# Layer 0 attention: score sums in six SBUF buffers instead of the PSUM bank, and a shifted order of transposes, value products and row writes

**Profiler page.** How to read it: one execution, slowest core, us unless ns; L and a number is a source line. 1 busy time by engine, 2 the same in 40 slices (tenths; PEclk the granted TensorE clock), 3 DMA queues, 4 the chain that set the end, 5 groups by cost and what they waited for, 6 DMA issues and landing times.

```text
span 2035.1 us, 38986 instructions
## 1 busy us (share of the span) xinstructions
PE 1877.4 (92%) x13494; PEld 1471.1 (72%) x13494; DVE 1516.0 (74%) x3871; ACT 1475.8 (73%) x2979; POOL 1198.9 (59%) x1027
## 2 busy tenths in 40 slices
PE   4999999999999996889988999999999888889998
PEld 3677777777777773555777878888887666668797
DVE  7677777777787874473488888888889777754686
ACT  6788888888888885344466677777776677775675
POOL 3888989898888883365354555555556444447200
PEclk7999999999999998699999999999999899999999
DMA  6998888898888882101000000000010000012001
GB/s 189 311 286 271 271 283 269 284 282 265 285 261 279 274 260 83 53 1 41 1 6 1 1 1 1 1 1 1 1 33 1 1 1 1 1 47 79 12 1 42
DMA packets 140361, 228.03 MB, mean 112 GB/s; under 512 B 14918, under 2 KB 96966, under 8 KB 139654
## 3 DMA queue, kind: packets, MB, share of 16 engines
q1 hardware_dynamic: 139222, 220.57, 34.4%
q10 hardware_dynamic: 944, 4.98, 0.6%
HBM read 140.17 MB, written 85.33 MB: 111 GB/s over the span
## 4 chain that ended last, share of the span: by engine, by line
PE 42%; DVE 7%; ACT 6%; POOL 2%; issue 2%; DVEq 0%; ACTq 0%; POOLq 0%
PE PS L157 10%; PE PS L339 8%; PE PS L161 8%; PE PS L163 8%; PE PS L162 8%; ACT AR L167 4%; ACT L167 2%; DVE AR L185 1%; DVE DR L181 1%; ACT PT L171 1%; DVE PT L181 1%; POOL AR L176 1%; DVE AR L176 1%; DVE AR L193 1%; POOL X L181 0%
## 5 line engine op out<-in xcount | busy, mean ns | idle before, releaser
L167 ACT ACTIVATE AR<-PS,AR 128x512 f32<-128x512 f32 x1024 | 704.5, 695 | 162.3 <-PE PS L339 68.1
L339 PE MATMUL PS<-ident,AR 128*128 128x128 f32 x3816 | 581.2, 277 | 31.3 <-DVE PT L181 18.1
L339 PEld LDWEIGHTS PS<-ident,AR 128*128 128x128 f32 x3816 | 444.8, 142 | 124.8 <-issue 42.9
L157 PE MATMUL PS<-AR 128*128 128x128 bf16 (+7 forms) x4126 | 472.4, 357 | 35.4 <-DVE AR L1402 13.8
L181 POOL TENSOR_TENSOR AR<-AR 128x512 f32<-128x512 f32 (+7 forms) x325 | 386.0, 1201 | 186.9 <-DVE AR L181 69.3
L207 DVE CUSTOM_DVE_ANT_0 PS<-PS,AR 128x512 f32<-128x512 f32 x512 | 353.4, 695 | 166.5 <-PE PS L587 161.2
L176 POOL TENSOR_SCALAR AR<-AR 128x512 f32<-128x512 f32 (+1 forms) x146 | 252.0, 1727 | 267.8 <-DVE AR L1806 200.0
L157 PEld LDWEIGHTS PS<-AR 128*128 128x128 bf16 (+4 forms) x4126 | 297.8, 131 | 138.1 <-issue 90.2
L171 ACT ACTIVATE AR<-PS 128x512 f32<-128x512 f32 (+3 forms) x596 | 356.0, 599 | 49.3 <-PE PS L157 25.8
L193 DVE TENSOR_REDUCE AR<-PS 128x1 f32<-128x512 f32 x384 | 263.9, 688 | 82.4 <-PE PS L163 75.7
L171 ACT ACTIVATE PT<-PS 128x512 fp32r<-128x512 f32 x320 | 191.5, 599 | 163.2 <-PE PS L339 129.1
(11 more groups left out here) (177 smaller groups left out, 3069.4 us busy)
## 6 DMA issues: line engine op xcount, KB each, us to landing
XN<-scr SPq DMA_DIRECT2D x85, 768.0 KB, 5.5
scr<-AR SPq DMA_DIRECT2D x134, 256.0 KB, 3.2
AR<-scr SPq DMA_DIRECT2D x43, 768.0 KB, 5.5
scr<-AR SPq DMA_DIRECT2D x244, 128.0 KB, 2.5
AR<-qsc SPq DMA_DIRECT2D x96, 192.0 KB
qsc<-AR SPq DMA_DIRECT2D x16, 384.0 KB, 3.8
qsc<-AR SPq DMA_DIRECT2D x16, 256.0 KB, 3.4
AR<-in_wgu SPq DMA_DIRECT2D x16, 256.0 KB, 3.0
```

The lines of the kernel that those rows point to most:

```text
L157: return pe.e.matmul(out, lhsT, rhs, start=start, stop=stop)
L167: return ac.e.activation(out, in_, func, bias=bias, scale=scale, accum_out=accum)
L339: return pe.e.transpose(out, in_, ident[0:k, 0:k])
```

**Starting point.**

- median of 3 runs: 2034.37 us (2033.54 to 2036.16)
- the profiled execution: 2036.92 us
- its span in the trace: 2035.1 us
- granted TensorE clock, mean: 0.967
- busy: PE, DVE, ACT, POOL: 92%, 74%, 73%, 59% of the span

**Reference program.**

```python
scores = jnp.einsum('bhqd,bhkd->bhqk', q, k) / scale
rel = build_relative_position(S, S, BUCKETS, MAX_REL)
pos_k = (rel_embeddings @ Wk + bk).reshape(2 * ATT_SPAN, nH, d)
pos_k = jnp.transpose(pos_k, (1, 0, 2))
c2p_att = jnp.einsum('bhqd,hpd->bhqp', q, pos_k)
c2p = jnp.take_along_axis(c2p_att, c2p_pos, axis=-1)
p2c_att = jnp.einsum('bhkd,hpd->bhkp', k, pos_k)
p2c = jnp.swapaxes(jnp.take_along_axis(p2c_att, p2c_pos, axis=-1), -1, -2)
scores = scores + (c2p + p2c) / scale
probs = jax.nn.softmax(scores, axis=-1)
ctx = jnp.einsum('bhqk,bhkd->bhqd', probs, v)
```

**Patch.**

- `least` on DVE writes the sum of scores and position term to `PB`, which has six buffers instead of three, and the exponential works in place there. PE refills a score bank after `least` (semaphore `s_mx`) instead of after the exponential (`s_ex`).
- The transposes come five steps behind the scores and the copies six, instead of four and five. The value products of a group come one part at a time at steps 0, 2, 4, 6 behind its last block's copy, instead of two at step 2 and two at step 6.
- The rows in `GG` hold only the 1,024 values, without the zeros between them; for the first six heads the zeros are written to DRAM by transfers of their own from a tile of zeros, whose place the copies use later.
- The step products "g0" of the later batches come with the far products: the far matmul has 64 output rows for each side instead of 32, of which 16 hold them, and PE transposes these instead of eight small matmuls. They move from step 15 to step 22 of a batch.

```diff
-        SEL, SELD = A0.take(2, 16, 2), A0.take(2, 16)
+        SELF = A0.take(2, 64)
+        SEL, SELD = SELF[:, :, 0:32].rearrange("p x (h y) -> p x h y", y=2), SELF[:, :, 32:48]
-        GG = [A0.take(ROW) for _ in range(2)]
+        GG = [A0.take(1024) for _ in range(2)]
-        PBN = 3
+        PBN = 6
-        AHEAD = {"q": 1, "k": 3, "far": 13, "g0": 15, "v": 51}
-        XF_OUT = {2: "q", 4: "k", 14: "far", 16: "g0"}
+        AHEAD = {"q": 1, "k": 3, "far": 13, "g0": 22, "v": 51}
+        XF_OUT = {2: "q", 4: "k", 14: "far", 23: "g0"}
...
                     for x in range(2):
-                        ins = mm(pe, ps[32 * x:32 * x + 32, :], flat(SEL[:, x]), XF[:, x, :], True, True)
+                        ins = mm(pe, ps[64 * x:64 * x + 64, :], SELF[:, x], XF[:, x, :], True, True)
                 elif what == "g0":
-                    pe.wait_ge(*emptied[number["k", b, 0]])
-                    for x in range(2):
-                        for q in range(4):
-                            ins = mm(pe, ps[:, 64 * x + 16 * q:64 * x + 16 * q + 16], XF[:, x, q * 128:q * 128 + 128], SELD[:, x],
+                    pe.wait_ge(*emptied[number["k" if b == 0 else "far", b, 0]])
+                    for q in range(4):
+                        if b:
+                            ins = tr(pe, ps[:, q * 128:q * 128 + 128], XF[:, 2, q * 128:q * 128 + 128])
+                            continue
+                        for x in range(2):
+                            ins = mm(pe, ps[:, q * 128 + 64 * x + 32:q * 128 + 64 * x + 48], XF[:, x, q * 128:q * 128 + 128], SELD[:, x],
...
                 if v >= 3:
-                    pe.wait_ge(s_ex, v - 2)
+                    pe.wait_ge(s_mx, v - 2)
...
-                if 0 <= u - 4 < 4 * NBH:
-                    p_tr(u - 4)
+                if 0 <= u - 5 < 4 * NBH:
+                    p_tr(u - 5)
...
                 G, r = divmod(u - 21, 16)
-                if 0 <= G < 4 * NB and r in (2, 6):
-                    pv(G, r // 2 - 1)
+                if 0 <= G < 4 * NB and r in (0, 2, 4, 6):
                     pv(G, r // 2)
...
+                if v >= PBN:
+                    dv.wait_ge(t_mm, v - PBN + 1)
-                add_least(dv, S, S, CW[:, at:at + 512], MX[:, v % 8:v % 8 + 1]).then_inc(s_mx, 1)
+                add_least(dv, PB[v % PBN], S, CW[:, at:at + 512], MX[:, v % 8:v % 8 + 1]).then_inc(s_mx, 1)
...
             def exp(v):
                 ac.wait_ge(s_mx, v + 1)
-                if v >= PBN:
-                    ac.wait_ge(t_mm, v - PBN + 1)
-                act(ac, PB[v % PBN], PS[:, v % 3, :], ACT.Exp, bias=MX[:, v % 8:v % 8 + 1], scale=-1.0).then_inc(s_ex, 1)
+                act(ac, PB[v % PBN], PB[v % PBN], ACT.Exp, bias=MX[:, v % 8:v % 8 + 1], scale=-1.0).then_inc(s_ex, 1)
 
             def p_out(v):
                 n, ib = divmod(v, 4)
                 ac.wait_ge(t_mm, v + 1)
                 if n >= PTN:
                     ac.wait_ge(pv_mm, (n - PTN) // 4 + 1)
+                elif n == 2:
+                    for k in range(2):
+                        ac.wait_ge(wr[k], written(SLOTS - 2 + k))
...
-                if 0 <= u - 5 < 4 * NBH:
-                    p_out(u - 5)
+                if 0 <= u - 6 < 4 * NBH:
+                    p_out(u - 6)
...
-                pieces = ((0, 576), (576, 512), (1088, 512))
-                if n >= SLOTS:
-                    pieces = ((0, 512),)
-                    for x in range(2):
-                        sp.e.dma_start(bass.AP(scr.tensor, at + ROW_D + 576 * x, [[ROW, 128], [256, 2], [1, 128]]),
-                                       GD(n % 2)[:, x]).then_inc(wr[n % 2], 16)
-                for first, width in pieces:
-                    sp.e.dma_start(bass.AP(scr.tensor, at + first, [[ROW, 128], [1, width]]), W[:, first:first + width]).then_inc(wr[n % 2], 16)
+                if n < SLOTS:
+                    for first, step, times, width in ((512, 1024, 2, 64), (704, 576, 2, 128), (960, 0, 1, 192)):
+                        sp.e.dma_start(bass.AP(scr.tensor, at + first, [[ROW, 128], [step, times], [1, width]]),
+                                       zero[:, 0:times * width].rearrange("p (a b) -> p a b", a=times)).then_inc(done, 16)
+                sp.e.dma_start(bass.AP(scr.tensor, at, [[ROW, 128], [1, 512]]), W[:, 0:512]).then_inc(done, 16)
+                for o in range(2):
+                    frames = strided(W[:, 512 + 128 * o:640 + 128 * o], (256, 2), (1, 128))
+                    sp.e.dma_start(bass.AP(scr.tensor, at + ROW_D + 576 * o, [[ROW, 128], [256, 2], [1, 128]]), frames).then_inc(done, 16)
```

More of the change, by code:

```diff
@@ L347, in program @@
         steps, window, bvt = A0.take(2, 128), A0.take(256), A0.take(128)
-        colb, pat, mask16, far, gdif = A0.take(2), A0.take(3), A0.take(16), A0.take(2), A0.take(1)
+        few, mask16 = A0.take(8), A0.take(16)
+        colb, pat, far, gdif = few[:, 0:2], few[:, 2:5], few[:, 5:7], few[:, 7:8]
         relT, oh, bkt = ptb[:, 0, 0, 0:64], ptb[0:64, 0, 1, 0:258], ptb[0:64, 0, 2, 0:128]
@@ L360, in program @@
         VA = [A0.take(4, 16, 9) for _ in range(2)]
-        GG = [A0.take(ROW) for _ in range(2)]
-        GD = lambda k: strided(GG[k][:, ROW_D:ROW_D + 128], (576, 2), (256, 2), (1, 128))
+        GG = [A0.take(1024) for _ in range(2)]
         XNf = XN[:, :, :].rearrange("p a b -> p (a b)")
@@ L404, in program @@
         PLACES = (((0, 2, 1, 3), (1, 1, 4, 2), (2, 0, 1, 1)), ((0, 0, 1, 3), (1, 3, 2, 2), (2, 4, 1, 1)))
-        NQW = 16 * 7
+        NQW = 16 * 8
         G_AT = {0: (2, 0), 1: (2, 1), 2: (3, 0), 3: (3, 1), 4: (4, 0), 5: (4, 1), 6: (5, 0), 7: (5, 1)}
@@ L478, in program, with written @@
                 emptied.append((m_dv, n_dv))
+        def written(n):
+            return 96 * min(n // 2 + 1, SLOTS // 2) + 48 * max(0, n // 2 + 1 - SLOTS // 2)
         def loaded(en, G):
@@ L669, in split @@
             def split(k, half):
-                n = 64 if k == 2 else 128
-                P, x, tmp = PARTS[k][0:n], XF[0:n, k, :], TMP0[k][0:n]
+                P, x, tmp = PARTS[k], XF[:, k, :], TMP0[k]
                 dv.wait_ge(sp_a, SPLIT0[k, half])
@@ L703, in l0_dv @@
             norm_stats(dv, 0, NT0, 1, False)
-            dv.step(dv.e.memset(SEL, 0.0))
+            dv.step(dv.e.memset(SELF, 0.0))
             dv.settle()
@@ L741, in g_out @@
                 if n >= 2:
[L742 to L749, removed]
+                    dv.wait_ge(wr[n % 2], written(n - 2))
+                tt(dv, GG[n % 2][:, 512 * x:512 * x + 512], band_bank(n, x), flat(TMP[:, x]), ALU.add).then_inc(g_o, 1)
             def least(v):
@@ L865, in xf_out @@
                         ac.wait_ge(p_cr, 2 * 16 * (b - 1))
-                    copy(ac, G0A[b % 2], ps[:, 0:128].rearrange("p (x q h) -> p x q h", x=2, q=4)).then_inc(m_ac, 1)
+                    steps_of = ps.rearrange("p (q x c) -> p x q c", q=4, x=2)
+                    copy(ac, G0A[b % 2], steps_of[:, :, :, 32:48]).then_inc(m_ac, 1)
                 elif what == "far":
-                    copy(ac, XF[0:64, 2, :], ps[0:64, :]).then_inc(m_ac, 1)
+                    copy(ac, XF[:, 2, :], ps).then_inc(m_ac, 1)
                 else:
@@ L872, in split_ac @@
             def split_ac(b, k, half):
-                n = 64 if k == 2 else 128
-                P, x, tmp = PARTS[k][0:n], XF[0:n, k, :], XR[0:n]
+                P, x, tmp = PARTS[k], XF[:, k, :], XR
                 if half == 0:
@@ L882, in split_ac @@
                     ac.wait_ge(sp_p, 6 * b + 2 * k + 1 if b else SPLIT0[k, 0])
-                    copy(ac, P[:, 1], tmp if b else TMP0[k][0:n]).then_inc(sp_a, 1)
+                    copy(ac, P[:, 1], tmp if b else TMP0[k]).then_inc(sp_a, 1)
             def exp(v):
                 ac.wait_ge(s_mx, v + 1)
-                if v >= PBN:
-                    ac.wait_ge(t_mm, v - PBN + 1)
-                act(ac, PB[v % PBN], PS[:, v % 3, :], ACT.Exp, bias=MX[:, v % 8:v % 8 + 1], scale=-1.0).then_inc(s_ex, 1)
+                act(ac, PB[v % PBN], PB[v % PBN], ACT.Exp, bias=MX[:, v % 8:v % 8 + 1], scale=-1.0).then_inc(s_ex, 1)
             def p_out(v):
@@ L1072, in q_write @@
                 if k == 2:
-                    sp.e.dma_start(bass.AP(qsc.tensor, base, [[1536, 64], [1, 1536]]),
-                                   flat(PARTS[2][0:64])).then_inc(qw[b % 2], 16)
+                    for x in range(2):
+                        dst = bass.AP(qsc.tensor, base + x * 32 * 1536, [[1536, 32], [1, 1536]])
+                        sp.e.dma_start(dst, flat(PARTS[2][64 * x:64 * x + 32])).then_inc(qw[b % 2], 16)
                     return
@@ L1109, in write @@
                     sp.wait_ge(rd[(n - SLOTS) % 3], 16 * ((n - SLOTS) // 3 + 1))
-                at, W = n % SLOTS * 128 * ROW, GG[n % 2]
-                pieces = ((0, 576), (576, 512), (1088, 512))
-                if n >= SLOTS:
-                    pieces = ((0, 512),)
-                    for x in range(2):
```

(9 more changed lines are left out.)

**Forecast.** The prediction took no engine as sole limit: engines hold each other up through three PSUM score banks. Gain 38 us, zeros 3 lost, g0 about as much saved, summed to about 35 us less: 1999 us, range 1974 to 2027.

**After the run.** New time over old: 1.0068, so slower.

The changed kernel took 2049.94 us (median of 4 runs, 2045.37 to 2052.98) against 2033.95 us before in the same comparison: ratio 1.0068, 95% interval 1.0054 to 1.0082. It is slower by about 14 us. The span of the profiled execution grew from 2035.1 to 2051.2 us.

What follows compares the result with a forecast made beforehand.

Steps and rivals of the forecast that it cites:

- 62.1 us of 600: Layer 0 main loop: PE's waits for score banks the exponential has not read; at most 74 us to give back.
- The forecast gain of 38 us: Layer 0 main loop: fullest engine share, DMA at 0.88, rises to 0.93, so the loop shrinks by 5.4%, 38 us.
- The early first visit: Rival: each of 32 groups' first value product waits one exponential and one copy; 42 us lost, 2076 us; slower given 0.11.
- The zeros in transfers of their own: First six rows: many small transfers where the DMA share is already 1.00; 3 us lost allowed.
- The exponential from SBUF: Main loop on ACT: a copy took 646 ns from SBUF, 608 from PSUM; at most 19 us, mostly fitting idle time.
- 3 us saved: Transposed g0: saves PE about as much as the 3 us allowed for the zero pieces.
- The 431 records: Exponentials counted from 100 to 700 us, giving 1.39 us a step and a loop of about 713 us.
- the 35 us of the sum: Whole kernel: the terms together, about 35 us less, giving the forecast of 1999 us.

**Why the prediction was wrong.**

The changed kernel was forecast at 1999 us and took 2049.94, 0.68% more than before. **The main cause is the new order of the value products: a group's four parts are multiplied at four visits, one part at each, instead of at two visits of two parts.** With the two visits put back at their old steps and all else as changed, the kernel took 2033.91 us, ratio 0.9986 to the kernel before: 16.7 us came back, more than the whole loss. The new order has the first visit two steps earlier as well; the table takes the two apart.

| the changed kernel with value products at | ratio to the kernel before | interval |
|---|---|---|
| four visits, the first early (the change) | 1.0068 | 1.0054 to 1.0082 |
| four visits, none early | 1.0077 | 1.0062 to 1.0092 |
| two visits, both two steps early | 1.0053 | 1.0039 to 1.0067 |
| two visits, none early | 0.9986 | 0.9977 to 0.9995 |

- **The step that failed: the prediction took 62.1 us of 600 for time that PE loses behind score banks which the exponential has not read yet, and let the change give it back.** Those 62.1 us were a wait of PE's weight loads. In the timeline the weight loader was idle 0.86 us behind nearly every visit of value products, while PE's matmul row was occupied by those products; the semaphore named beside it needs to be no more than the last one to come in the meantime. PE's matmuls themselves waited 8.4 us in those 600 us (6.7 for the exponential, 1.7 for DVE). PE was nearly full, and the change brought it more to do.
- **The bank's earlier release was worth nothing.** With PE again waiting for the exponential, the changed kernel took 2047.27 us, ratio 1.0058 against 1.0068, no difference beyond the intervals. The forecast gain of 38 us had no stall to come from.
- **That PE's own work is on the path** was measured by leaving out half of the value products of the kernel before: about 55 us less work of PE (an estimate from their rows in both traces) made the kernel 2.1% (42 to 43 us) faster, 77% of it. So the loop is not held by waits between engines alone, as the prediction had it; but ACT and POOL were then busy 92 of 100 us and the DMA share was 0.92, so these are likely to come next. The Trainium skill, in "Perfetto Trace Analysis", section "Identifying the Most-Contended Engine", calls PE's matmul busy share no good measure of how close PE is to its roofline, and would judge its headroom by the arithmetic done (MFU) and the busy share of its weight loads. Here the trace differs for the weight loads: the matmul row (98 of 100 us) told better than they did (74 of 100 us) that work taken from PE would shorten the kernel.
- **The price of a visit was left out.** The prediction didn't count the visits. In the trace a visit of one part adds about 1.15 us to its step and a visit of two parts 2.03; two more visits in each of 32 groups make an estimate of 17 us. With four visits of which none is early, nothing was saved (ratio 1.0077, against 0.9986 with two visits, none early): the number of visits alone is enough for the whole loss.
- **The early first visit was named as the danger, and sized at 42 us.** It is real: two visits moved up by two steps cost 0.67% (13.6 us) against two visits at the old steps, as PE stands there for ACT's copy of the same step (9.3 us in the matmul row in 600 us). In the changed kernel it stood 8.2 us. The 42 us were one exponential and one copy at each of 32 groups; in the traces the stops of over 1 us came only at the first group of a batch, seven times in the loop. But beside four visits it adds nothing that shows: 1.0068 with it, 1.0077 without. The two losses don't add; that PE's stop at an early visit lets ACT catch up, which PE otherwise pays for at the transposes (11.9 us of waits with four late visits, 3.4 in the change), fits the traces but was not tested. So either of the two alone keeps most of the loss (1.0053 with two early visits, 1.0077 with four late ones); only both put back together returned it.
- **The small terms.** The zeros in transfers of their own were put at 3 us lost, without a row for the size; the new row writes with these transfers, alone on the kernel before, cost 0.16% (3.3 us, interval 0.06 to 0.25%). The exponential from SBUF took 722 ns against 699, 12 us of ACT's time in 512 steps. No cost of it shows: the kernel with two late visits has it and isn't slower than before, though a small cost could be covered by another part's gain. That kernel is 0.14% faster than before; which of the remaining parts gives that was not run. One candidate is g0, which the prediction put at 3 us saved: before, a batch's g0 products held PE 1.71 us until the next scores, transposed about 0.5 us, an estimate of 8 us over seven batches.
- **Two slips in the sum changed little.** The 431 records that gave the step's length held 12 that are not exponentials; with 419 the step is 1.43 us and the loop 733 us (735.6 in the trace), not 1.39 and 713, and the forecast gain 39 us instead of 38. And the named terms, 38 less 3 plus 3, add to 38; the 35 us of the sum take off 3 more that it doesn't name.

**What to carry to other kernels.**

Before a wait of PE's weight loads is taken for a stall, look at what PE's matmul row does in the same time; here an idle time of the same length behind the same kind of matmul, whatever semaphore stood beside it, was time in which PE worked. Count how often a full engine changes from one kind of work to another, not only how much of each it has: the same parts in twice as many visits cost 0.9% here (ratio 1.0077 against 0.9986). And a consumer that is moved up to the step in which its input is made should be tried alone: here it took over the producer's delay, 0.67% with two visits.

**What the runs showed of the hardware.**

A part of the value products (four products with 9 columns of weights and 512 moved columns in float32, whose results lie beside each other; eight records in the trace) costs PE 1.01 us when two follow each other and about 1.15 us when it stands alone between transposes and scores. In the timelines a visit adds something on both sides: 0.53 us instead of 0.43 from the start of the transposes to the next matmul, and 0.28 us instead of 0.22 from the first scores to the next. A visit of two parts adds about the same there (0.57 and 0.28 us), once for both, and its products take 1.83 us instead of twice 0.97. The weight loader is idle for 0.86 us behind nearly every visit, in every kernel here. Why the change of work costs this was not tested.
